# VectorE's order at the start of a fused loop body: v's low part moved ahead of two other pieces of work

### What is the reference?

```
h = relu(layernorm(x));  x = x + graph_attention(h)              # layer 0
h = relu(layernorm(x));  x = x + multi_head_attention(h, adj)    # layer 1
h = relu(layernorm(x));  x = x + gated_graph_network(h, adj)     # layer 2, three steps
h = relu(layernorm(x));  x = x + (adj @ h) @ W + bias            # layer 3

# layer 1, per graph, 8 heads of 32
q, k, v = h @ Wq + bq, h @ Wk + bk, h @ Wv + bv
out = softmax(q k^T / sqrt(32) + mask) @ v;   return out @ Wo + bo

# layer 2, three times
a = adj @ h                       # neighbour sums, used for both halves of av
z = sigmoid(a W3 + h U3 + b);  r = sigmoid(a W4 + h U3 + b)
hv = tanh(a W5 + (r * h) U5 + b)
h = (1 - z) * h + z * hv
```

### What was edited?

VectorE's list for the first part of a body is reordered. `v_low` (two instructions, one for each half of the group's v) now stands first. Before, it stood behind `a_low` (the low part of the neighbour sums, two instructions) and behind `normalise` (four instructions, the rows of the next group that starts layer 2). No instruction is added or removed, and no other engine's list is touched.

```diff
             def body(now):
                 step, before = now.steps[0], now.before[0]
+                if now.now:
+                    v_low(now.now)
                 if step:
                     a_low(step)
                 if now.start:
                     dve.wait_ge(att.rows_lo, (now.norm.index if now.norm else GROUPS) * CHUNKS)
                     normalise(gru, now.start)
-                if now.now:
-                    v_low(now.now)
                 if now.start:
                     rows_low(gru, now.start, streams[now.g.parity].rows)
                 if before:
```

### Where does the old version spend its time?

One profiled execution on the slowest core, in us unless ns is written; L12 is line 12 of the kernel. 1 busy time (PEld: TensorE's weight loads), 2 busy tenths in 40 slices (PEclk: granted clock), 3 DMA queues, 4 the chain that ended last, 5 costly groups with the idle time before them and its releaser, 6 DMA issues. The chain is left out here.

```text
span 1525.2 us, 30740 instructions
## 1 busy us (share of the span) xinstructions
PE 1218.9 (80%) x10406; PEld 719.1 (47%) x10406; DVE 1032.3 (68%) x2806; ACT 876.0 (57%) x1771; POOL 851.8 (56%) x779
## 2 busy tenths in 40 slices
PE   0676673455698989989898998989898999996576
PEld 0555561233354555445455444545554555543465
DVE  6788984456748676675867677586777565441797
ACT  1676762444575656657565665656665575442574
POOL 3366663144555656565656656565665666443585
PEclk9999996767899999999999999999999999998799
DMA  4420000244354334435343443533434353210023
GB/s 143 125 70 0 0 1 14 45 84 77 56 91 76 64 63 77 73 59 94 74 63 66 74 74 59 95 68 60 76 63 75 69 80 70 39 28 15 28 90 103
DMA packets 322419, 98.44 MB, mean 65 GB/s; under 512 B 301936, under 2 KB 322160, under 8 KB 322288
## 3 DMA queue, kind: packets, MB, share of 16 engines
q1 hardware_dynamic: 322288, 96.70, 33.1%
HBM read 12.79 MB, written 8.39 MB: 14 GB/s over the span
## 5 line engine op out<-in xcount | busy, mean ns | idle before, releaser
L61 PE MATMUL mid_gate_ps<-mid_aT,w_split 128*128 128x512 f16 x1152 | 281.2, 402 | 8.4 <-ACT mid_r L1163 8.4
L61 PEld LDWEIGHTS mid_gate_ps<-mid_aT,w_split 128*128 128x128 f16 x1152 | 114.5, 103 | 162.1 <-issue 30.8
L1052 POOL TENSOR_TENSOR mid_rh<-mid_r,mid_rh 128x512 f16<-128x512 f32 x96 | 109.7, 1163 | 136.1 <-ACT mid_rh L1169 136.1
L916 DVE CUSTOM_DVE_ANT_0 mid_score<-mid_side_ps,mask_bias 128x128 f32<-128x128 f32 x512 | 114.3, 286 | 79.7 <-PE mid_side_ps L1381 57.9
L1074 POOL TENSOR_TENSOR mid_prob<-mid_score,mid_prob 128x512 f16<-128x512 f32 x128 | 153.0, 1216 | 25.7 <-ACT mid_prob L1203 25.7
L1194 ACT ACTIVATE mid_score<-mid_score,mid_row_min 128x128 f32<-128x128 f32 x512 | 160.5, 391 | 11.7 <-DVE mid_row_min L916 11.6
L1041 POOL TENSOR_TENSOR mid_new<-mid_new,mid_h 128x512 f32<-128x512 f32 x96 | 122.6, 1289 | 58.4 <-ACT mid_new L1148 57.8
L1046 POOL TENSOR_TENSOR mid_hT<-mid_h,mid_hT 128x512 f16<-128x512 f32 x64 | 72.7, 1157 | 133.7 <-ACT mid_hT L1158 133.7
L878 DVE TENSOR_TENSOR mid_aT<-mid_a_ps,mid_aT 128x512 f16<-128x512 f32 x96 | 65.4, 692 | 111.9 <-ACT mid_aT L1153 111.9
L61 PE MATMUL mid_a_ps<-mid_rh,w_split 128*128 128x512 f16 x576 | 132.3, 379 | 4.3 <-POOL mid_rh L1052 4.3
L61 PE MATMUL mid_gate_ps<-mid_hT,w_split 128*128 128x512 f16 x576 | 134.7, 384 | 0.0
(11 more groups left out here) (145 smaller groups left out, 2720.4 us busy)
## 6 DMA issues: line engine op xcount, KB each, us to landing
x_res<-in_x SPq DMA_DIRECT2D x16, 512.0 KB, 3.8
out<-x_res SPq DMA_DIRECT2D x16, 512.0 KB, 2.9
raw_weights<-in_weights SPq DMA_DIRECT2D x1, 3328.0 KB, 15.3
mid_probT<-mid_prob SPq DMA_TRANSPOSE x64, 4.5
mid_mixedT<-mid_mixed_split SPq DMA_TRANSPOSE x64, 2.6
rows<-in_rows SPq DMA_DIRECT2D x1, 512.0 KB, 4.1
mid_rows<-mid_hT SPq DMA_TRANSPOSE x32, 5.2
raw_weights<-in_weights SPq DMA_DIRECT2D x1, 256.0 KB, 2.8
```

Of the source, the lines that this page charges most:

```text
L61: last = pe.matmul(out, stationary(a, c), moving(b, c), start=start and c == 0 and n == 0, stop=stop and c == chunks - 1 and n == len(PART ...
L916: last = dve.tensor_tensor_reduce(score[x.parity][:, 4 * h + i, :], side_ps[:, i, nodes(h)], k.mask_bias[:, 0, :], -scale, FAR, ALU.add, A ...
L1052: pool.tensor_tensor(rh[:, LO, c, :], r[:, c, :], rh[:, HI, c, :], ALU.subtract).then_inc(rh_lo, 1)
```

### How long did it take before?

| quantity | before |
|---|---|
| time, median of 3 | 1522.29 us (1522.18 to 1522.39) |
| profiled execution, its own time | 1527.14 us |
| its span | 1525.2 us |
| PE busy | 1218.9 us (80%) |
| DVE busy | 1032.3 us (68%) |
| ACT busy | 876.0 us (57%) |
| POOL busy | 851.8 us (56%) |
| mean granted TensorE clock | 0.927 |

### Faster or slower?

The edit saved 1.7% of the run time.

| quantity | before | changed |
|---|---|---|
| time, median | 1522.34 us (1522.18 to 1522.55, 4 runs) | 1497.41 us (1495.08 to 1498.32, 4 runs) |
| ratio to before | 1 | 0.9834 (95% interval 0.9817 to 0.9851) |
| profiled execution, its own time | 1527.14 us | 1495.08 us |
| its span | 1525.2 us | 1493.2 us |
| PE, DVE, ACT, POOL busy | 1218.9, 1032.3, 876.0, 851.8 us | 1196.5, 1031.8, 872.3, 838.6 us |

The change saves 24.9 us, 1.7%. VectorE has as much work as before, and TensorE, whose list is untouched, is busy 22 us less.

The account below looks back on a forecast made before the run. The prediction took TensorE as the engine with least slack in the loop, idle before the first scores. It forecast 12 bodies x 1.3 us = 16 us, 1522 - 16 = 1506 us, with a range of 1496 to 1516 us.

Parts of the forecast that it names:

- more of the 4.3 us is kept: Low end of the range: bodies keeping more of the some 4.3 us by which scores and reset gate's products start earlier.
- TensorE stands still before the scores because v's low part is behind the normalisation, and the change takes that away: Body start: TensorE waits 4.30 us in the body shown, 43.2 us over eleven bodies; the change removes this.
- VectorE's later steps keep their place: VectorE after normalisation: the rows' low part starts near 815.7 as before; everything behind, up to the reset product, stays.
- 0.35 us was forecast: Neighbour sums' split on VectorE: ends about 0.35 us later, as v's 1.28 us mostly fits into 0.93 us idle.
- TensorE's lead turns into waits for the reset gate and the masks, and only VectorE's idle time before the old state is added to x is won: After the scores: TensorE waits for ScalarE's reset gate and VectorE's masks; VectorE's 1.35 us wait for transposes is won.
- 1.3 us a body, times 12, is 16 us: Main term: candidate products wait for the old state's addition, so each of 12 bodies gains about 1.3 us.
- TensorE's transposes, which VectorE needs before it adds the old state, come late because the scores start 4.3 us late: Before the old state's addition: VectorE waits 1.35 us for transposes, done in time once scores start some 4.3 us earlier.
- The other side, a later normalisation that delays all of VectorE's list: VectorE's rows, renewal, masks, reset product slip past the 1.35 us gap: 0.5 us a body net, 1528 us; slower 0.06.

### Why the prediction's time held: the right wait, an incomplete reason and a main term too small

The main cause of the measured outcome, 1522.34 us down to 1497.41 us, is TensorE's clock. In the kernel before TensorE stood idle for 3.8 us on average (bodies 2 to 12 of the loop, counted by those with three gate steps) while it waited for v's low part, and the granted clock fell from 1.00 to about 0.5, that is from 2.4 to 1.2 GHz, for the scores and gates behind the wait: in one body 0.51 over 5.85 us. The change removes the idle time, and with it the fall: over 480 to 1060 us the granted clock went from 0.96 to 1.00. Filling the wait with repeated matmuls, with the old order kept and the scores starting as late as before, brought the time from 1523.1 us, the kernel before in the same series, to 1502.9 us; putting a wait of about the same length (3.9 us) into the changed kernel took it to 1523.6 us.

Of TensorE's clock the Trainium skill, "TensorE: Matmul & The Clock Gate", section "What's actually happening", says that the half rate is the state of an idle engine and that activity releases it. The traces agree in the main: the gates' 24 matmuls took 5.35 us behind idle times of 1.73 and 3.14 us, and 6.4 to 7.8 us behind idle times of 4.3 to 4.6 us. In one body of the kernel before they took 6.85 us behind an idle time of 1.93 us, so the length of that one wait does not decide it alone.

The prediction does not name the clock. Its time of 1506 us held (1496 to 1516 us was the range), but the measured time lies near the low end, and the reason given for that end, that more of the 4.3 us is kept, says nothing of the clock: that the range reached so far is in part luck.

Point by point, with the seventh body as the one that was read:

- **TensorE stands still before the scores because v's low part is behind the normalisation, and the change takes that away.** Right: in that body the wait went from 4.30 us to none. Of the eleven waits, 43.2 us in all, that it started from, one of 5.3 us comes ahead of these bodies, at 280.68 us, and is still there in the changed kernel; the waits of the first, twelfth and thirteenth body (6.63, 4.07 and 3.14 us) stand in the trace under another name, as issue.
- **VectorE's later steps keep their place.** Right in the body that was read: from its start the rows' low part starts after 7.73 us instead of 7.88 us, the reset product ends after 14.81 us instead of 14.93 us. The split ends 0.1 us later, where 0.35 us was forecast. On average over bodies 2 to 12 the reset product ends 0.55 us earlier than before.
- **TensorE's lead turns into waits for the reset gate and the masks, and only VectorE's idle time before the old state is added to x is won.** Right in kind: that idle time went from 1.35 us to none in this body and from 1.60 to 0.00 us on average, and TensorE got waits of 1.92 us for the reset gate and 1.05 us for the masks. It is not all that is won.
- **1.3 us a body, times 12, is 16 us.** This is the step that was too small, as 24.9 us was measured: a body gained 2.3 us on average in bodies 2 to 12 and 4.1 us in the first, 29.2 us in 12 bodies of the two traces, of which 27.15 us were left at the end of the loop. The term was read from one body, in which the candidates moved by 1.6 us; it was one of the mildest, since its slow stretch was short. In the ninth body the gates took 7.80 us at the low clock against 6.53 us there, and the candidates moved by 2.9 us. Where the low clock lasts long it also delays the reset gate and with it VectorE's reset product (14.94 us on average before, 14.39 us after), which the forecast held fixed.
- **TensorE's transposes, which VectorE needs before it adds the old state, come late because the scores start 4.3 us late.** Incomplete. In a body of the kernel before that waited 3.14 us but kept the full clock, the candidates started 15.01 us into the body, against 14.91 us without the wait. The late start had slack; the low clock behind it used the slack up and more. A gates row of 6.53 us for 24 matmuls, beside 5.34 us elsewhere in the same trace, stood in the trace of the kernel before the change.
- **The other side, a later normalisation that delays all of VectorE's list.** It did not come: the normalisation starts 0.1 us later in the body that was read. Even with v's low part between the split and the normalisation, where it starts 1.1 us later, the rows' low part starts only 0.04 us later than in the changed kernel and the time is 1501.2 us.

What stays open: no run has the early start together with the low clock. By an estimate from measured rows, with scores from 4.03 us on as in the changed kernel, 0.76 us to the gates and 7.80 us of gates as in the ninth body of the kernel before, and 1.04 us of transposes, these would end about 13.6 us into the body, ahead of the 14.73 us at which VectorE adds the old state in the changed kernel. So the low clock may have cost this much only because it came behind a late start. Open too is how much of the 3.8 us between the order with v's low part between split and normalisation and the changed kernel is real, as the runs of the two just overlap (1498.20 to 1503.36 us, 1495.08 to 1498.32 us). In the profiled executions, bodies 2 to 13, the granted clock was at 0.50 in four stretches of 3.4 us with that order and in one with the changed kernel, so the place on VectorE need not be what differs.

### What carries over to other kernels?

Price a wait of TensorE by two terms: the idle time itself, which may have slack behind it, and the speed of the matmuls after it. To see the second term, compare the duration of the same group of matmuls behind the wait and elsewhere in the trace, or read the granted clock in a stretch just behind it. Where every loop body repeats such a wait, read several bodies before multiplying one. A repeated product that fills a wait (here 12 matmuls, 2.75 us) is a cheap way to tell the two terms apart, and with the old order kept it brought 20 us here.

### What did the runs show of the hardware?

- The clock falls behind idle times that differ little from those that leave it alone: a wait of 3.14 us in the kernel before kept the full clock, one of 3.38 us in another of its bodies was followed by gates that took 7.7 us, and one of 1.93 us in a third by gates that took 6.85 us. In the changed kernel the granted clock was 0.50 from 740.37 us on for 3.4 us, and the 12 candidate matmuls there took 4.45 us instead of 2.76 us, though no wait of TensorE in the 15 us ahead of it was longer than 1.16 us.
- The same normalisation, four instructions on VectorE, takes 3.06 us or 4.11 us. Single ones take 0.40 us, or mostly 1.2 to 1.5 us where GpSimd works beside them, and each of the long ones ends 0.15 us after a GpSimd instruction that runs beside it. (One that began when a GpSimd instruction had 0.2 us left still took 0.40 us.) In the changed kernel three of the four are long, with v's low part between the split and the normalisation only two, which is where that order got its 1.1 us back. The Trainium skill, "SBUF — State Buffer", section "Who interferes with whom", says that a VectorE instruction in a two-port mode, which `tensor_scalar` can enter, contends with GpSimd for the pair of ports that they share, and that the one that issues first holds the pair for its whole instruction while the other blocks. The ends of these instructions agree, but no run here takes GpSimd's work away to show it, and none shows the mode.
